# Attention row sums: two TensorE rounds a unit instead of three, and shared tiles added on VectorE

## The diff under test

The rounds of a unit become two: one of twelve tiles after the twelfth whole three (`inside[11]`), and the last as it was. VectorE takes the whole threes 0 to 7 and 12 to 15 of a unit, where it took 0, 1, 4 to 8 and 11 to 15. Of a three that a unit shares with the one before it, VectorE adds the unit's own tiles (512 or 1,024 columns), in an instruction of its own; such threes are in two of three units. Semaphore counts follow.

```diff
--- before.py
+++ after.py
@@ -276,29 +276,34 @@
 
 
 
+
     NKT = NU * NALL
     NX = (NKT + 2) // 3
     tiles = lambda X: range(3 * X, min(3 * X + 3, NKT))
-    DVE_X, ROUNDS, DOTS = [], {}, {}
+    DVE_X, ROUNDS, DOTS, SHARED, ADDED, nadd = [], {}, {}, {}, {}, 0
     LAST_X = [(NALL * u + NALL - 1) // 3 for u in range(NU)]
     for u in range(NU):
         xa_ = (NALL * u + 2) // 3
         inside = list(range(xa_, (NALL * u + NALL) // 3))
-        DVE_X.append([inside[i] for i in (0, 1, 4, 5, 6, 7, 8, 11, 12, 13, 14, 15)])
+        DVE_X.append([inside[i] for i in (0, 1, 2, 3, 4, 5, 6, 7, 12, 13, 14, 15)])
         end = LAST_X[u]
-        for lo, hi in ((xa_ - 1, inside[3]), (inside[9], inside[10]), (inside[16], end)):
-            ks = [T for X in range(max(lo, 0), hi + 1) if X not in DVE_X[u] for T in tiles(X) if T // NALL == u]
-            ROUNDS[hi] = (u, ks, hi == inside[3], hi == end)
+        for lo, hi in ((inside[8], inside[11]), (inside[16], end)):
+            ROUNDS[hi] = (u, [T for X in range(lo, hi + 1) for T in tiles(X) if T // NALL == u], hi == inside[11], hi == end)
+
+        if 3 * xa_ > NALL * u:
+            SHARED[u] = xa_ - 1
+        for n, X in enumerate([inside[1]] + ([xa_ - 1] if u in SHARED else []) + DVE_X[u][2:]):
+            ADDED[X] = nadd + n + 1
+        ADDED[inside[0]] = nadd + 1
+        nadd += len(DVE_X[u]) - 1 + (u in SHARED)
         if u >= 1:
             DOTS[inside[1]] = u - 1
-    NADD = len(DVE_X[0]) - 1
     assert sorted(T for u, ks, a, z in ROUNDS.values() for T in ks) == \
-        [T for T in range(NKT) if T // 3 not in DVE_X[T // NALL]]
+        [T for T in range(NKT) if T // 3 not in DVE_X[T // NALL] and T // 3 != SHARED.get(T // NALL)]
 
     ROUND_N = {X: i + 1 for i, X in enumerate(sorted(ROUNDS))}
     UNIT_R = [ROUND_N[LAST_X[u]] for u in range(NU)]
     SUMMED = {T // 3: ROUND_N[X] for X in sorted(ROUNDS) for T in ROUNDS[X][1]}
-    ADDED = {X: NADD * u + max(k, 1) for u in range(NU) for k, X in enumerate(DVE_X[u])}
     USED = {X: X + 1 for X in range(NX)}
 
     Y_N = {u: i + 1 for i, u in enumerate(u for u in range(NU) if u % 3 != 2)}
@@ -395,7 +400,7 @@
 
 
         for cb in range(NCB):
-            g.wait_ge(dn_done, UNIT_R[7 + cb] + 2)
+            g.wait_ge(dn_done, UNIT_R[7 + cb] + 1)
             g.dma_start(out=wo_sb[:, cb * D:(cb + 1) * D], in_=woT[cb * 128:(cb + 1) * 128, :]).then_inc(wo_in, 16)
 
         def gate_up(n):
@@ -409,9 +414,9 @@
             g.dma_start(out=cat(wdq_sb[n % 13][:, 0:nd * 512], nd),
                         in_=rows(wd[f0 * 128:(f0 + nd) * 128, j * 512:(j + 1) * 512])).then_inc(wd_in[n % 13], 16)
 
-        g.wait_ge(dn_done, UNIT_R[24] + 2)
+        g.wait_ge(dn_done, UNIT_R[24] + 1)
         g.dma_start(out=cat(wg_sb[0][:, :], NCB), in_=rows(wg_r[0])).then_inc(wgu_in[0], 16)
-        g.wait_ge(dn_done, UNIT_R[25] + 2)
+        g.wait_ge(dn_done, UNIT_R[25] + 1)
         g.dma_start(out=cat(wu_sb[0][:, :], NCB), in_=rows(wu_r[0])).then_inc(wgu_in[0], 16)
         g.wait_ge(corr_done, NU)
         g.dma_start(out=cat(rup_sb[:, :], NCB), in_=rows(rup)).then_inc(rup_in, 16)
@@ -609,6 +614,7 @@
             v.tensor_tensor(YT_sb[:, h * TPC + qb * 512: h * TPC + (qb + 1) * 512], yraw_sb[:, :], rdn_sb[:, :],
                             ALU.mult).then_inc(corr_done, 1)
 
+        pa = Tally()
         for u in range(NU):
             if u >= 1:
                 unit_end(u - 1)
@@ -618,17 +624,22 @@
                 if k == 0:
                     P0 = P
                 elif k == 1:
-                    v.tensor_tensor(pacc_sb[:, :], P0[:, :], P[:, :], ALU.add).then_inc(pacc_done, 1)
+                    v.tensor_tensor(pacc_sb[:, :], P0[:, :], P[:, :], ALU.add).then_inc(pacc_done, pa.up())
                 else:
-                    v.wait_ge(pacc_done, NADD * u + k - 1)
-                    v.tensor_tensor(pacc_sb[:, :], P[:, :], pacc_sb[:, :], ALU.add).then_inc(pacc_done, 1)
+                    v.wait_ge(pacc_done, pa.n)
+                    v.tensor_tensor(pacc_sb[:, :], P[:, :], pacc_sb[:, :], ALU.add).then_inc(pacc_done, pa.up())
                 if k == 1 and u >= 1:
                     project(u - 1)
+                if k == 1 and u in SHARED:
+                    n = 3 - NALL * u % 3
+                    acc = pacc_sb[:, 0:n * 512]
+                    v.wait_ge(pacc_done, pa.n)
+                    v.tensor_tensor(acc, P_sb[SHARED[u] % 8][:, 1536 - n * 512:1536], acc, ALU.add).then_inc(pacc_done, pa.up())
                 if k == 3 and u >= 1:
                     inverse(u - 1)
                 if k == 8 and u >= 1:
                     divide(u - 1)
-            v.wait_ge(pacc_done, NADD * (u + 1))
+            v.wait_ge(pacc_done, pa.n)
             for k in range(1, 3):
                 v.tensor_tensor(pacc_sb[:, 0:512], pacc_sb[:, 0:512], pacc_sb[:, k * 512:(k + 1) * 512], ALU.add).then_inc(dve_seq, dv.up())
                 v.wait_ge(dve_seq, dv.n)
```

## The program it belongs to

```python
q, k = _rms_norm(q), _rms_norm(k)
attn = jnp.einsum('bhqd,bhkd->bhqk', q, k) * scale
attn = jax.nn.softmax(attn, axis=-1)
y = jnp.einsum('bhqk,bhkd->bhqd', attn, v)
vn = v / jnp.maximum(jnp.linalg.norm(v, axis=-1, keepdims=True), L2_EPS)
y = y - jnp.sum(y * vn, axis=-1, keepdims=True) * vn
```

## Baseline

| | |
|---|---|
| time, median of 3 runs | 2796.15 us (2795.41 to 2796.35) |
| the profiled execution's own time | 2797.97 us |
| span of its slowest core (all cores: 2782.4 to 2796.4) | 2796.4 us |
| TensorE busy, of that span | 2724.2 us (97%) |
| ScalarE busy | 1458.6 us (52%) |
| VectorE busy | 1371.6 us (49%) |
| chain that ended last: TensorE's share | 88% |
| from 1200 to 1400 us, within attention: TensorE, ScalarE, VectorE busy | 199.71, 188.17, 167.22 us |

### Profiler output for the unedited kernel

One profiled execution on the slowest core, in us unless ns is written; L12 is line 12 of the kernel. 1 busy time (PEld: TensorE's weight loads), 2 busy tenths in 40 slices (PEclk: granted clock), 3 DMA queues, 4 the chain that ended last, 5 costly groups with the idle time before them and its releaser, 6 DMA issues.

```text
span 2796.4 us, 40004 instructions; the slowest of 8 cores (2782.4 to 2796.4 us)
## 1 busy us (share of the span) xinstructions
PE 2724.2 (97%) x14010; PEld 1210.1 (43%) x14010; DVE 1371.6 (49%) x1759; ACT 1458.6 (52%) x1551; POOL 105.8 (4%) x179
## 2 busy tenths in 40 slices
PE   5999999999999999999999999999999999999998
PEld 2444454444333333333333334444444444444443
DVE  3551455553788888888888885620000000000015
ACT  3665566665999999999999993320000000000011
POOL 0000000000000000000000000000000000011100
PEclk9999999999999999999999999999999999999999
DMA  7643333331001122312212116454343343359435
GB/s 181 159 126 78 114 128 130 127 133 61 19 13 17 20 28 28 39 28 32 29 30 28 43 11 101 149 106 83 69 76 63 74 74 62 61 97 133 74 51 196
DMA packets 100193, 214.66 MB, mean 77 GB/s; under 512 B 35272, under 2 KB 64456, under 8 KB 88464
## 3 DMA queue, kind: packets, MB, share of 16 engines
q0 software_dynamic: 50272, 91.91, 20.7%
q1 hardware_dynamic: 49440, 120.14, 14.7%
q10 hardware_dynamic: 288, 0.04, 0.0%
HBM read 281.62 MB, written 22.35 MB: 109 GB/s over the span
## 4 chain that ended last, share of the span: by engine, by line
PE 88%; DMA 5%; DVE 3%; ACT 2%; issue 2%; POOL 0%; DVEq 0%; ACTq 0%; SPq 0%; POOLq 0%
PE S_ps L1135 16%; PE yT_ps L1092 15%; PE opb L1260 11%; PE gu L1231 11%; PE gu L1243 10%; PE kq_ps L1009 9%; PE v_ps L982 6%; PE cps L1199 2%; PE dn_ps L1110 2%; PE tp_ps L965 2%; DMA xa<-x_my 2%; DMA wk_sb<-wk_r 1%; DVE bst L448 1%; PE ssq_ps L1016 1%; PE gu L1247 1%
## 5 line engine op out<-in xcount | busy, mean ns | idle before, releaser
L879 ACT ACTIVATE P_sb<-S_ps 128x1536 bf16<-128x1536 f32 (+1 forms) x683 | 933.8, 1474 | 58.8 <-PE S_ps L1135 55.8
L624 DVE TENSOR_TENSOR pacc_sb<-P_sb,pacc_sb 128x1536 f32<-128x1536 bf16 x320 | 562.4, 1757 | 65.8 <-ACT P_sb L879 44.4
L1135 PE MATMUL S_ps<-qth,KV_sb 128*128 128x512 bf16 x2048 | 553.1, 378 | 3.4 <-DVE KV_sb L482 2.0
L1092 PE MATMUL yT_ps<-P_sb,KV_sb 128*128 128x512 bf16 x2048 | 553.3, 379 | 0.2
L936 ACT ACTIVATE hid<-gu 128x512 bf16<-128x512 f32 x86 | 51.3, 597 | 574.5 <-PE gu L1248 574.5
L722 DVE TENSOR_TENSOR hid<-hid,gu 128x512 bf16<-128x512 bf16 x86 | 59.1, 687 | 579.1 <-ACT hid L936 579.1
L1231 PE MATMUL gu<-xn2T,wg_sb 128*128 128x512 bf16 x1376 | 312.1, 380 | 3.8 <-DMA wu_sb<-wu_r 3.8
L1243 PE MATMUL gu<-xn2T,wu_sb 128*128 128x512 bf16 x1376 | 311.0, 379 | 0.0
L1092 PEld LDWEIGHTS yT_ps<-P_sb,KV_sb 128*128 128x128 bf16 x2048 | 199.5, 97 | 243.0 <-issue 1.1
L1260 PE MATMUL opb<-wdq_sb,hid 128*128 128x512 bf16 x1376 | 302.4, 379 | 0.0
L1135 PEld LDWEIGHTS S_ps<-qth,KV_sb 128*128 128x128 bf16 x2048 | 164.3, 97 | 310.3 <-issue 194.4
(11 more groups left out here) (129 smaller groups left out, 1963.3 us busy)
## 6 DMA issues: line engine op xcount, KB each, us to landing
xa<-x_my SPq DMA_DIRECT2D x70, 1024.0 KB, 6.1
wg_sb<-wg_r POOLq DMA_DIRECT2D x43, 512.0 KB, 5.2
wu_sb<-wu_r POOLq DMA_DIRECT2D x43, 512.0 KB, 7.2
wdq_sb<-wd POOLq DMA_DIRECT2D x40, 512.0 KB, 8.7
KV_sb<-wq_r POOLq DMA_DIRECT2D x16, 512.0 KB, 7.3
rdn_sb<-rdd SPq DMA_DIRECT2D x32, 256.0 KB, 5.1
wo_sb<-woT POOLq DMA_DIRECT2D x16, 512.0 KB, 6.0
out<-xa SPq DMA_DIRECT2D x8, 1024.0 KB, 6.3
```

Source lines behind the costliest of these rows:

```text
L624: v.tensor_tensor(pacc_sb[:, :], P[:, :], pacc_sb[:, :], ALU.add).then_inc(pacc_done, 1)
L879: a.activation(P_sb[X % 8][:, 0:n], S_ps[X % 2][:, 0:n], AF.Exp).then_inc(e_done, 1)
L1092: mm = te.matmul(yT_ps[:, :], KVh[:, u // (2 * NKV), NT + kt * 128:NT + (kt + 1) * 128], P_sb[X % 8][:, (T % 3) * 512:(T % 3 + 1) * 512], ...
L1135: mm = te.matmul(S_ps[i % 2][:, (T % 3) * 512:(T % 3 + 1) * 512], KVh[:, h // NKV, kt * 128:(kt + 1) * 128], qth[h % 2][:, qb * 512:(qb + ...
```

## Timing with the edit

About level: a run takes 0.4% less time than it did.

The changed kernel takes 2784.8 us (median of 6 executions), the kernel before beside it 2795.79 us: 11.0 us less. The ratio is 0.996, with a 95% interval of 0.9945 to 0.9974, so the kernel is faster by 0.26% to 0.55%. (A few executions of every kernel here, up to 3314 us, were disturbed; ratios and the medians given for the experiments leave them out.) The profiled execution took 2784.37 us, its slowest core 2782.8.

The account below looks back on a forecast made before the run. TensorE and ScalarE together were taken to bound attention. Held-up time 0.35 us less a unit, counted as 0.31 us after what the loop wins back, gave 10 us over 32 units: 2786 us, range 2781 to 2793.

Parts of the forecast that it names:

- reached the end: After attention: the 10 us gained over 32 units shortens the whole kernel, since what follows attention waits for TensorE.
- The pace of attention and who waits: In attention: TensorE and ScalarE set the pace; a six-matmul round holds the loop up 0.57 us, and ScalarE waits too.
- The price of a round of twelve: TensorE's merged round: three steps, about 0.77 us; held-up time falls from 1.14 to about 0.79 us a unit.
- What the loop wins back: TensorE's loop after each round: some hundredths won back, now only once, so 0.31 us a unit is counted, not 0.35.
- VectorE's further work: VectorE in two of three units: 512 or 1,024 columns more, some 0.6 or 1.2 us, fitting into its idle time.
- The other side: VectorE's run ends late; ScalarE waits about 1 us a unit, or TensorE for last sums: 2818 us; chance of slower 0.08.

## Afterwards

### Why the prediction was right

The main cause of the 11.0 us (2795.79 to 2784.8 us) is one step of matmuls taken off TensorE in each of the 32 units. TensorE sums tiles into the row sums four side by side, and a round of six takes two such steps, as one of eight does. Ahead of a unit's last round, two rounds of six to eight tiles took four steps, one or two of them not full; the one round of twelve takes three full ones. In 21 units the two rounds had 13 or 14 tiles, so there the shared tiles had to go to VectorE as well for three steps to be enough. Cutting the twelve into six and six again, with everything else of the change in place, lengthened attention by 9.3 us; cutting them into eight and four, three full steps in two rounds, by only 1.2 us. So the step is worth 8.1 us of attention's 11.5, 0.25 us a unit (1.17 us held up against 0.97, the rest won back after the shorter round), and the merging of two rounds into one as such 1.2 us. The other 2.1 us (993.1 against 990.9 us of attention, the kernel before against the one with six and six) are left when steps and rounds are the same. Two things differ there, where the first round stands in the unit and what VectorE adds; no run parts them. What attention gained reached the end, as predicted: 11.5 us in attention, 11.0 us in the kernel.

- *The pace of attention and who waits.* The prediction held that the loop of TensorE and ScalarE sets the pace and that a round holds it up, ScalarE waiting behind its two score buffers. ScalarE's timeline shows it, before:

```profile
1296.66 9.51 ACT L879 ACTIVATE P_sb<-S_ps 128x1536 bf16<-128x1536 f32 x7 [0.45 <-PE S_ps L1135]
1306.58 13.74 ACT L879 ACTIVATE P_sb<-S_ps 128x1536 bf16<-128x1536 f32 x10 [0.41 <-PE S_ps L1135]
```

and in the changed kernel, where the second row is the same wait in another unit:

```profile
1302.10 12.20 ACT L890 ACTIVATE P_sb<-S_ps 128x1536 bf16<-128x1536 f32 x9 [0.64 <-PE S_ps L1146]
...
1270.58 13.54 ACT L890 ACTIVATE P_sb<-S_ps 128x1536 bf16<-128x1536 f32 x10 [0.64 <-DVE pacc_sb L630]
```

  Two waits of 0.45 and 0.41 us became one of 0.64 us. The difference, 0.22 us, is less than the 0.36 us that a unit gained (11.5 us of attention in 32 units), because the idle time shown is short of the loss: nine exponentials start and end within 12.20 us and one takes 1.45 us, so they follow each other by (12.20 - 1.45) / 8 = 1.344 us and overlap by 0.11 us. Each wait thus costs 0.11 us more than it shows, and (0.56 + 0.52) - 0.75 = 0.33 us comes near what two of the three kinds of unit gained, 0.34 and 0.35 us. By the Trainium skill's "ScalarE: Activation LUTs", section "What ACT_TABLE_LOAD costs", activations that follow each other overlap by about 93 ns; the trace is near that, with 0.11 us.

- *The price of a round of twelve.* The prediction put its occupation at 0.77 us, from the start of the round to the next scores, and it measured 1301.07 - 1300.31 = 0.76; it put the held-up time at 0.79 us and it was 0.805. The two rounds of before were put at 1.14 us together and were 0.595 + 0.575 = 1.17: the scores ahead of the round of eight start 1.94 us before those behind it (1295.69 us), which the rows read beforehand did not hold, and around the round of six it is 1.92 us. The difference, foreseen as 0.35 us, was 0.365.

```profile
1293.75 0.81 PE L1135 MATMUL S_ps<-qth,KV_sb 128*128 128x512 bf16 x3
```

- *What the loop wins back.* This term was put too high. The prediction took off 0.04 us a unit, since the loop wins time back after each round and one round fewer gives one occasion less. The first of the two rounds had stood where the loop was catching up from the unit's boundary in any case, and little was won back there on its account. With the shared tiles alone put back on TensorE at that place, as a round of one or two matmuls, the units with such a round took 0.34 and 0.35 us longer than in the changed kernel, so only 0.03 us of the 0.375 us by which it holds the loop up was won back. (The units without one took 0.07 us longer too, for which no reason is shown.) The three kinds of unit became 0.34, 0.35 and 0.39 us shorter by the change, where they were held up by 0.365 us less: in two of them 0.015 to 0.025 us was to be taken off, in the third nothing, and why that one gained more is open. Of the 0.05 us by which the measured 0.36 us a unit lies above the 0.31 us counted on, 0.015 is held-up time and the rest is this term.

- *VectorE's further work.* It was predicted to fit into idle time, and did: at the ends of the 32 units VectorE still waited for TensorE's values, 56.8 us in all in the changed kernel and 54.0 us before. The shared tiles moved to VectorE alone, with three rounds kept, changed nothing that can be measured (ratio 0.9996, 0.9984 to 1.0008), so taking 32 of 896 matmuls off TensorE won nothing measurable while the steps stayed as many. The move still matters, for without it the round of twelve needs a small round beside it: with that round, the kernel took 0.9986 of the time before in place of 0.996.

- *The other side.* The feared wait for a buffer behind VectorE's run of eight did not come. In the changed kernel 11 waits of ScalarE, 7.0 us in all, are put down to VectorE's adding, but they are the wait behind the round of twelve under another name: 0.64 us each, as behind the scores, and in the case shown 1.03 us after the scores' start at 1269.55 us, exactly as at 1302.10 us, 1.03 us after 1301.07. VectorE's add of the three whose buffer is taken there had ended some 4 us earlier (four adds in 7.35 us from 1260.86 us; it is the third).

```profile
1260.86 7.35 DVE L630 TENSOR_TENSOR pacc_sb<-P_sb,pacc_sb 128x1536 f32<-128x1536 bf16 x4
...
1269.55 0.82 PE L1146 MATMUL S_ps<-qth,KV_sb 128*128 128x512 bf16 x3
```

### What to carry to other kernels

Small matmuls side by side were paid here by the step, not by the piece: count the steps of every group, with its last one, and put groups together so that they come out full, before taking matmuls out. A pause in a loop of two engines costs its length less what the loop wins back after it, and that can be won only once: a pause that stands in the stretch where the loop is catching up from an earlier one costs nearly in full (here 0.34 of 0.375 us). A name behind a wait should be checked against when that engine had really finished.

### What had not been expected of the hardware

A step cost the same whether one, two or four matmuls were in it: rounds of one and of two tiles took 0.39 us, of four 0.40, of six 0.61, of eight 0.62, of twelve 0.83. The last rounds show it too, in the changed kernel's timeline of TensorE:

```profile
1282.53 0.39 PE L1117 MATMUL dn_ps<-phl_sb,ones_sb 128*32 128x512 bf16 x2
1282.53 1.25 PE L1121 MATMUL dn_ps<-P_sb,ones_sb 128*32 128x512 bf16 x16
...
1312.93 1.04 PE L1121 MATMUL dn_ps<-P_sb,ones_sb 128*32 128x512 bf16 x14
...
1343.12 1.25 PE L1121 MATMUL dn_ps<-P_sb,ones_sb 128*32 128x512 bf16 x15
```

With the two matmuls of VectorE's sums (the first row), 16 make four steps and 1.04 us, 17 and 18 make five and 1.25 us. Two of three units still pay a fifth step for one or two matmuls.

Passing to matmuls of 32 columns and back cost little: 0.16 us of a round's held-up time does not go with its steps, and the second of two rounds, where the loop could catch up, left 1.2 us in all, 0.04 us a unit. The Trainium skill's "TensorEngine Tiling (Array Packing)", section "Key Properties", says that a change of tiling mode drains TensorE; it gives no price, and the 0.16 us may hold such a drain, which no run here measured by itself.
